# Second pass of a convolution block: the high parts of image chunks made on ScalarE, relus over two PSUM banks, hidden values stored by half

### What is the reference?

```python
x_att = jnp.concatenate([xa1, xa2, xa3, xa4], axis=1)
return x + conv(jax.nn.relu(bn(conv(x_att, mlp_w1))), mlp_w2)
```

### Which lines change?

ScalarE now makes the high parts of the image's two chunks, between the two halves of the relus of the image ahead, and VectorE only the low parts, behind its copy of tokens instead of ahead of it. The hidden banks are ordered by half and then by chunk, so that one relu covers both chunks of a half (128x1024 over two banks, four relus an image become two), and `hsr` and `hsp` lie by half. The second product reads them so. A half's banks are written again once its relu is done; the counts of the semaphores follow.

```diff
@@ -796,24 +796,35 @@
             act.wait_ge(m_scale, 1)
             act.wait_ge(zero_st, 16 * (SLOTS // P // 4))
 
-            def relu_hidden(b, p):
+            def image_high(b):
+
+                for c in range(2):
+                    if not isinstance(b, int) or b > 0:
+                        act.wait_ge(h_full, b * 4 + c - 1)
+                    act.sem_inc(act_chain, 1)
+                    copy(xap[:, c, 0, :], res[:, bass.ts(b * 2 + c, N512)]).then_inc(xap_hi, 1)
+
+            def relu_hidden(b, p, more=True):
                 if not isinstance(b, int) or b >= 2:
                     act.wait_ge(conv_full, b - 1)
-                for c in range(2):
-                    act.wait_ge(hsp_lo, b * 2 + c + 1)
-                    for half in range(2):
-                        k = 2 * c + half
-                        act.wait_ge(h_full, b * 4 + k + 1)
-                        nc.scalar.activation(hsr[:, c, half * N512:(half + 1) * N512], bank(k), ACT.Relu,
-                                             bias=mlp_scale[:, 2 + half:3 + half], scale=mlp_scale[:, half:half + 1]).then_inc(h_relu, 1)
-                    act.wait_ge(h_relu, b * 4 + 2 * c + 2)
-                    copy(hsp[:, p, c, 0, :], hsr[:, c, :]).then_inc(hsp_hi, 1)
-
+                for half in range(2):
+                    act.wait_ge(hsp_lo, b * 2 + half + 1)
+                    act.wait_ge(h_full, b * 4 + 2 * half + 2)
+                    nc.scalar.activation(hsr[:, half, :].rearrange("p (k n) -> p k n", k=2), ps[:, 2 * half:2 * half + 2, :], ACT.Relu,
+                                         bias=mlp_scale[:, 2 + half:3 + half], scale=mlp_scale[:, half:half + 1]).then_inc(h_relu, 1)
+                    act.wait_ge(h_relu, b * 2 + half + 1)
+                    copy(hsp[:, p, half, 0, :], hsr[:, half, :]).then_inc(hsp_hi, 1)
+                    if half == 0 and more:
+                        image_high(b + 1)
+
+            image_high(0)
             relu_hidden(0, 0)
             relu_hidden(1, 1)
-            with act.Fori(0, B // 2 - 1) as i:
+            with act.Fori(0, B // 2 - 2) as i:
                 for p in range(2):
                     relu_hidden(i * 2 + 2 + p, p)
+            relu_hidden(B - 2, 0)
+            relu_hidden(B - 1, 1, False)
 
             act.wait_ge(aw_ld, 5 * 16)
             act.wait_ge(prep_raw, 1)
@@ -1043,13 +1054,13 @@
             pe.wait_ge(mlp2_lo, 1)
 
             def hidden(b):
-                for c in range(2):
-                    pe.wait_ge(xap_lo, b * 2 + (CHUNKS * 3 // 4 + c + 1))
-                    for half in range(2):
-                        k = 2 * c + half
-                        if not (isinstance(b, int) and b == 0):
-                            pe.wait_ge(h_relu, b * 4 + k - 3)
-                        hidden_half(c, half, bank(k)).then_inc(h_full, 1)
+                for half in range(2):
+                    if not (isinstance(b, int) and b == 0):
+                        pe.wait_ge(h_relu, b * 2 + half - 1)
+                    for c in range(2):
+                        if half == 0:
+                            pe.wait_ge(xap_lo, b * 2 + (CHUNKS * 3 // 4 + c + 1))
+                        hidden_half(c, half, bank(2 * half + c)).then_inc(h_full, 1)
 
             def conv(b, p):
 
@@ -1058,7 +1069,7 @@
                 for c in range(2):
                     for half in range(2):
                         ins = three(bank(4 + c), lambda h: mlp2p[:, h, half * C:(half + 1) * C],
-                                    lambda h: hsp[:, p, c, h, half * N512:(half + 1) * N512], half == 0, half == 1)
+                                    lambda h: hsp[:, p, half, h, c * N512:(c + 1) * N512], half == 0, half == 1)
                 ins.then_inc(conv_full, 1)
 
             def tokens(b, p):
@@ -1562,15 +1573,11 @@
             spread(mv[:, 4:6, 1], 4, n=2)
             bn_scale(mv[:, 4:6, 0], 4, mlp_scale[:, 0:2], mlp_scale[:, 2:4], n=2).then_inc(m_scale, 1)
 
-            def split_image(b):
+            def image_low(b):
 
                 for c in range(2):
-                    if not isinstance(b, int) or b > 0:
-                        dve.wait_ge(h_full, b * 4 + 2 * c - 2)
-                    link.alone()
-                    chunk = res[:, bass.ts(b * 2 + c, N512)]
-                    link(v.tensor_copy(xap[:, c, 0, :], chunk))
-                    tt(xap[:, c, 1, :], chunk, f32(xap[:, c, 0, :]), ALU.subtract).then_inc(xap_lo, 1)
+                    dve.wait_ge(xap_hi, b * 2 + (CHUNKS * 3 // 4 + c + 1))
+                    tt(xap[:, c, 1, :], res[:, bass.ts(b * 2 + c, N512)], f32(xap[:, c, 0, :]), ALU.subtract).then_inc(xap_lo, 1)
 
             def residual(b, p, loads):
 
@@ -1586,17 +1593,17 @@
             dve.wait_ge(mlp2_hi, 1)
             tt(mlp2p[:, 1, :], mlp2[:, :], f32(mlp2p[:, 0, :]), ALU.subtract).then_inc(mlp2_lo, 1)
             for b in range(3):
-                split_image(b)
+                image_low(b)
             residual(0, 0, 16)
             with dve.Fori(0, B // 2 - 2) as i:
-                link.loop(i, 10)
+                link.loop(i, 2)
                 for p in range(2):
                     b = i * 2 + 1 + p
-                    split_image(b + 2)
                     to_place(b - 1)
+                    image_low(b + 2)
                     residual(b, 1 - p, i * 16 + 16 + 16 * p)
             link.leave(B // 2 - 2)
-            split_image(B - 1)
+            image_low(B - 1)
             for b in range(B - 3, B):
                 to_place(b - 1)
                 residual(b, b % 2, b // 2 * 16 + 16)
@@ -1926,10 +1933,10 @@
             with pool.Fori(0, B // 2) as i:
                 link.loop(i, 4)
                 for p in range(2):
-                    for c in range(2):
-                        pool.wait_ge(hsp_hi, i * 4 + p * 2 + c + 1)
+                    for half in range(2):
+                        pool.wait_ge(hsp_hi, i * 4 + p * 2 + half + 1)
                         link.alone()
-                        g.tensor_tensor(hsp[:, p, c, 1, :], hsr[:, c, :], f32(hsp[:, p, c, 0, :]), ALU.subtract).then_inc(hsp_lo, 1)
+                        g.tensor_tensor(hsp[:, p, half, 1, :], hsr[:, half, :], f32(hsp[:, p, half, 0, :]), ALU.subtract).then_inc(hsp_lo, 1)
             link.leave(B // 2)
 
             pool.wait_ge(k_free, 1 + B)
```

### What did one profiled run look like?

The page is one execution under the profiler, slowest core; times in us unless marked ns, Lnnn a source line. Parts: engine busy times, 40 slices in busy tenths (PEclk is TensorE's granted clock), DMA queues, the critical chain, the costliest instruction groups (busy, mean ns, idle before and its releaser), DMA issues. The chain is left out here.

```text
span 2878.7 us, 54059 instructions
## 1 busy us (share of the span) xinstructions
PE 2457.9 (85%) x16096; PEld 2068.2 (72%) x16096; DVE 2072.6 (72%) x4198; ACT 1098.9 (38%) x1600; POOL 1409.4 (49%) x1257
## 2 busy tenths in 40 slices
PE   3769732978877999999999999999958999999945
PEld 1212211656656999999999999999957888888944
DVE  4899975999985666767666667667625777777843
ACT  3655452346642333333333333333313333333412
POOL 1775511656652455544545554445444666566620
PEclk9989855999997999999999999999979999999965
DMA  8452945012117000000000000000003222222259
GB/s 193 121 129 79 249 93 115 0 51 66 58 61 237 10 17 17 17 17 17 15 12 16 17 17 17 15 13 11 11 10 94 71 71 78 74 62 69 76 190 291
DMA packets 201330, 199.63 MB, mean 69 GB/s; under 512 B 21214, under 2 KB 173788, under 8 KB 200192
## 3 DMA queue, kind: packets, MB, share of 16 engines
q1 hardware_dynamic: 172032, 133.12, 17.5%
q10 hardware_dynamic: 10752, 33.04, 3.8%
q0 software_dynamic: 18432, 32.34, 3.4%
HBM read 100.58 MB, written 96.99 MB: 69 GB/s over the span
## 5 line engine op out<-in xcount | busy, mean ns | idle before, releaser
L1965 POOL DMA_INDIRECT slots_x<-xg,sslot x256 | 253.5, 990 | 500.5 <-DVE sslot L1717 363.5
L1122 PE MATMUL ps<-va,pt 128*128 128x129 f32 x4096 | 498.0, 274 | 0.0
L833 ACT ACTIVATE pt<-ps 128x512 f32<-128x512 f32 x512 | 299.6, 597 | 485.8 <-PE ps L921 471.5
L1122 PEld LDWEIGHTS ps<-va,pt 128*128 128x128 f32 x4096 | 480.7, 191 | 3.5
L1989 POOL DMA_INDIRECT y_tok<-ye,ids x320 | 321.6, 1005 | 239.0 <-DVE ye L1780 144.6
L1660 DVE TENSOR_REDUCE nmax<-ps 128x1 f32<-128x1024 f32 x256 | 305.5, 1214 | 12.1 <-PE ps L1133 11.8
L1232 PE MATMUL ps<-w_sb,hm 128*128 128x128 f32 x2560 | 302.8, 277 | 0.0
L919 PE MATMUL ps<-qt,xt 128*128 128x256 f32 x1024 | 295.8, 289 | 1.5 <-DVE qt L1725 1.4
L1232 PEld LDWEIGHTS ps<-w_sb,hm 128*128 128x128 f32 x2560 | 296.4, 194 | 0.1
L921 PE MATMUL ps<-qt,xt 128*128 128x256 f32 x1024 | 288.6, 282 | 0.0
L920 PE MATMUL ps<-qt,xt 128*128 128x256 f32 x1024 | 288.5, 282 | 0.0
(11 more groups left out here) (307 smaller groups left out, 5534.3 us busy)
## 6 DMA issues: line engine op xcount, KB each, us to landing
slots_x<-p SPq DMA_DIRECT2D x80, 288.0 KB, 4.1
xe<-slots_x SPq DMA_DIRECT2D x80, 288.0 KB, 3.0
xin<-in_x SPq DMA_DIRECT2D x32, 512.0 KB, 3.3
y_tok<-zeros SPq DMA_DIRECT2D x64, 256.0 KB, 3.2
hm<-y_tok SPq DMA_DIRECT2D x32, 512.0 KB, 5.2
out<-ot ACTq DMA_DIRECT2D x32, 512.0 KB, 3.9
xc<-in_x SPq DMA_DIRECT2D x48, 256.0 KB, 5.6
res<-xc SPq DMA_DIRECT2D x32, 256.0 KB, 6.7
```

The source lines that it names most:

```text
L833: nc.scalar.activation(pt[:, qq % 2, 2 * kp:2 * kp + 2, :], ps[:, 4 + kp % 2, :].rearrange("p (k n) -> p k n", k=2), ACT.Exp).then_inc(exp ...
L1122: ins = mm(ps[:, 6 + q % 2, 0:C + 1], pt[:, q // 2 % 2, k, q % 2 * P:(q % 2 + 1) * P], va[:, k, :], start=(k == 0), stop=(k == TILES - 1))
L1965: g.indirect_dma_start(slots_x, bass.IndirectOffsetOnAxis(sslot[:, k:k + 1], 0), xg[:, k, :], None, bounds_check=SLOTS - 1, oob_is_err=Fal ...
```

### How long did it take before?

| | |
|---|---|
| time, median of 3 | 2839.05 us (2837.38 to 2889.61) |
| span of the profiled execution | 2878.7 us |
| the second pass in it | about 589 to 862 us |
| TensorE, VectorE, ScalarE, GpSimd busy, whole span | 85%, 72%, 38%, 49% |
| ScalarE's copy of one 128x512 chunk to its high part, in the first pass | 612/631/635 ns (min/median/max), x48 |
| eight transposes of an image, 707.84 us on | 1.09 us |

### What was expected?

VectorE, waiting for GpSimd, was taken to bound the pass at 8.15 us an image, and a chain of 7.2 us after the change: (8.15 - 7.2) x 32 = 30 us, 2839 - 30 = 2809 us, range 2792 to 2834.

### Faster or slower?

Run time went up by 0.63%.

The changed kernel takes 2853.92 us (median of 5 executions, 2850.53 to 2858.38). The kernel before has executions of two lengths: of 33 timed in this study 5 took 2827 to 2839 us and 28 took 2876 to 2895 us, with nothing between. Against its quick executions the ratio is 1.0063 (95% interval 1.0041 to 1.0085), so the changed kernel is 0.6% slower than these. Against seven executions of the long kind in one comparison the same changed kernel, timed again, took 2847.9 us and the ratio was 0.9876 (0.985 to 0.9902). Which kind is drawn decides the sign: over all 33 the kernel before has a mean of 2877 us, and the nine executions of the changed kernel have one of 2851 us. TensorE's mean granted clock doesn't separate the kinds: where it is on record it is 0.921 to 0.925 in quick executions and 0.923 to 0.929 in long ones.

A forecast was written before the change was run, and what follows sets the result against it.

The forecast's parts named there:

- the last sum: Whole kernel: the pass's saving of 30 us taken off 2839 us gives 2809 us.
- The saving of 30 us: In the pass: 8.15 us an image becomes 7.2, times 32, all of it ahead of the attention.
- That VectorE waits for GpSimd: In the pass: VectorE's casts and subtractions, mean 1.68 and 1.38 us, do little work and wait for GpSimd's operation to end.
- That this wait bounds the pass: In the pass: VectorE, busy 49.59 of 50 us, sets the pace at 8.15 us an image.
- The new chain: In the changed pass: relu, copy, high parts, GpSimd's subtraction, VectorE's low part to T+4.3, then 2.8 us of matmuls; 7.2 us.
- TensorE's floor: In the changed pass: TensorE's busy time, 6.8 us an image, is the floor, with the chain just above it.
- The way to the other side: In the pass: VectorE's second low part also waits for GpSimd's second subtraction; some 50 us longer, 2890 us; slower by over 2% 0.03.

### Why was the prediction wrong?

**Outcome and main cause.** 2809 us was predicted (2792 to 2834), as a gain of 30 us; 2854 us was measured, 0.6% slower than the quick executions of before. The change does to the pass what was forecast. What failed is the point that it was subtracted from. The turns of the kernel before have two patterns. In its trace VectorE waits for GpSimd in two instructions an image, and an image takes 8.33 us. With GpSimd held back once at the start of the pass, and no turn changed, the same turns take 6.46 us an image in the traced execution: 203.4 us from GpSimd's first to its last subtraction in place of 256.6. All six executions of it took 2832 to 2839 us, with a median of 2834 us. The unaltered kernel has executions at 2827 to 2839 us (5 of 33) and at 2876 to 2895 us (28). In both its traces the changed kernel has one pattern, of 7.19 us an image, between the two: 227 us, and its nine executions took 2842 to 2858 us. It is 30 us ahead of the long pattern and 23 us behind the quick one by GpSimd's subtractions, and by the ratio 0.0063 x 2838 = 18 us behind the quick executions.

That the unaltered kernel's own quick executions run the 6.46 us pattern is inferred, not seen. None of them was traced. It rests on the equal totals, and on the end of the pass, which comes 861.7 - 812.1 = 50 us earlier in the quick pattern (GpSimd's first instruction behind it). That is the distance between the two lengths, 2885 and 2834 us by their medians. The rival is that in these 5 of 33 some stage outside the pass is shorter. The four other kernels (the changed one, each half of the change alone, GpSimd held once) would then show it too, and none of their 23 executions is 45 us below its fellows; by an estimate from 5 in 33 the chance of that is (28/33)^23, about 2%. What decides between the patterns from one execution of the unaltered kernel to the next stays open.

**The step that failed** was in the last sum, "2839 - 30 = 2809": its first term, the time that the saving is taken off. The saving of 30 us (8.15 us an image, the mean of the long pass with its quicker first images, less 7.2, times 32) was read from an execution that spans 2878.7 us and measured 29.9 us there; it was taken off a median of 2839 us, which belongs to executions that, by the above, do not have this long pass. The two numbers stood in one table, 40 us apart, and should have been reconciled first. With one kind on both sides the sum is 2881 - 30 = 2851 us (2878.7 us and the 2 us by which a time exceeds its span in the other profiles, as 2886.04 over 2884.2), and 2848 to 2854 us was measured. A second sign was there as well. VectorE, which was said to set the pace, spent 3.9 us of each 8.33 waiting for GpSimd, and a limit that is made of waits depends on how two engines fall against each other.

**That VectorE waits for GpSimd** was right. A cast takes 0.42 us alone and 2.63 us where it starts just after one of GpSimd's subtractions; VectorE's operations on PSUM take 1.20 to 1.23 us, beside GpSimd or not. The Trainium skill, in SBUF — State Buffer, section Who interferes with whom, says that a cast in a two-port mode, and a `tensor_tensor` with both inputs in SBUF, need a port that GpSimd shares, and that whoever issues first keeps it for the whole instruction. The trace agrees with 0.42 against 2.63 us.

**That this wait bounds the pass** was right only for the traced execution and its kind. VectorE's amount of work isn't the limit: with the wide relus alone, and all casts left on VectorE, the kernel took 2835 us, the pass 207 us, and TensorE was busy 50.00 of 50 us. Nor are the four narrow relus: with GpSimd held once they are all there, and TensorE is busy 50.00 of 50 us as well.

**The new chain**, a relu and a copy of half 0, then the high parts, GpSimd's subtraction, VectorE's first low part and TensorE, ran as forecast, but for the high parts, which end 0.3 us sooner. The timeline of the changed kernel, ScalarE first, then VectorE, GpSimd and TensorE:

```profile
704.41 1.21 ACT L813 ACTIVATE hsr<-ps,mlp_scale 128x1024 f32<-128x1024 f32 x1 [1.67 <-PE ps L932]
705.65 1.06 ACT L672 ACTIVATE hsp<-hsr 128x1024 fp32r<-128x1024 f32 x1
706.61 1.14 ACT L672 ACTIVATE xap<-res 128x512 fp32r x2
...
711.60 1.21 ACT L813 ACTIVATE hsr<-ps,mlp_scale 128x1024 f32<-128x1024 f32 x1 [1.67 <-PE ps L932]
```

```profile
707.93 2.51 DVE L1580 TENSOR_TENSOR xap<-res,xap 128x512 fp32r<-128x512 f32 x2
```

```profile
706.88 2.41 POOL L1939 TENSOR_TENSOR hsp<-hsr,hsp 128x1024 fp32r<-128x1024 f32 x1 [1.36 <-ACT hsp L672]
...
710.11 2.59 POOL L1939 TENSOR_TENSOR hsp<-hsr,hsp 128x1024 fp32r<-128x1024 f32 x1 [0.82 <-ACT hsp L672]
```

```profile
705.14 0.40 PE L931 MATMUL ps<-xap,mlp1p 128*128 128x512 f32 x1
705.38 0.39 PE L932 MATMUL ps<-xap,mlp1p 128*128 128x512 f32 x1
705.61 1.04 PE L1080 MATMUL ps<-consts_sb,xin 128*128 128x128 f32 x8
...
709.89 0.50 PE L930 MATMUL ps<-xap,mlp1p 128*128 128x512 f32 x1 [0.45 <-DVE xap L1580]
```

The first matmuls of an image are done at T = 705.61, where the transposes start. The copy of half 0 ends at T+1.1 (forecast T+1.1), the high parts at T+2.1 (T+2.4), GpSimd's subtraction at T+3.7 (T+3.7), and TensorE goes on at T+4.3 (T+4.3). The relu comes again after 711.60 - 704.41 = 7.19 us (forecast 7.1 to 7.2).

**The two halves of the change together** are slower than either alone, which the prediction did not ask about. The high parts on ScalarE alone took 2838 us (6.85 us an image), the wide relus alone 2835 us, both 2848 to 2854 us. The traces suggest why, though no run takes this apart. With narrow relus ScalarE starts on the first bank while TensorE fills the second. That pair starts at 704.14 with its T at 706.04, 1.9 us ahead; the wide relu waits for both banks and starts 1.2 us ahead, and saves 0.27 us of its own time (1.21 for 1.48). That leaves 0.43 us an image by these starts and 7.19 - 6.85 = 0.34 us by the periods, 11 us over 32 images, and the totals differ by 10 us where both ran side by side. Beside VectorE's own casts the wide relus cost nothing (2835 us, as the quick executions of before); with the high parts on ScalarE the relus lie in the chain.

**TensorE's floor** was sized at 6.8 us from its busy time and measured 6.46 us, in turns where it is never idle. Busy time counts the end of a matmul ahead of each idle stretch as well: one is 0.40 us long, while the next in a row starts 0.23 us behind it (705.14 and 705.38 above).

**The way to the other side** that was named, VectorE's second low part caught by GpSimd's second subtraction (2890 us), did not occur: both low parts end at 710.44 and GpSimd's next subtraction comes at 710.11, and takes 2.59 us where the one ahead took 2.41.

### What carries over to other kernels?

Before a saving read from a trace is taken off a median, see that the traced execution is of the length of the median; where the span and the times differ by as much as a change is worth, the kernel may have two patterns, and the saving belongs to one of them. Where the busiest engine is busy with waiting for a neighbour, hold one engine once at the entry of the loop: if the whole loop becomes quicker, the limit is the way the two fall against each other and not their work, and one line may do what a rewrite was to do. And of a change in two halves make each alone as well: here each was 10 to 13 us quicker alone than both together, timed side by side.

### What did the runs show that was not expected?

- Turns that are the same instruction for instruction ran at 8.33 and at 6.46 us an image, to the end of the pass. With one wait at the entry six executions of six took 2832 to 2839 us, where the unaltered kernel was quick in 5 of 33.
- VectorE looks equally busy in both patterns (49.45 and 49.59 us of 50), since its waits count as busy. What tells them apart is how many instructions it finished in these 50 us (48 and 38), their single lengths (one an image held, or two), and TensorE's busy time (50.00 and 41.90 us).
- A cast that met GpSimd's subtraction ended 0.28 us behind the end of it (709.79 + 2.63 against 709.41 + 2.73), a two-input subtraction 0.55 us behind it (702.68 + 2.76 against 699.59 + 5.30), each 0.14 us less than it takes alone (0.42 and 0.69).
